# A mixed attention kernel: VectorE's matmul tasks move from the end of a step to its middle

**Profiler page.** One profiled execution on the slowest core, in us unless ns is written; L12 is line 12 of the kernel. 1 busy time (PEld: TensorE's weight loads), 2 busy tenths in 40 slices (PEclk: granted clock), 3 DMA queues, 4 the chain that ended last, 5 costly groups with the idle time before them and its releaser, 6 DMA issues.

```text
span 1347.6 us, 31375 instructions
## 1 busy us (share of the span) xinstructions
PE 1281.1 (95%) x12608; PEld 379.5 (28%) x12608; DVE 1248.7 (93%) x1308; ACT 1170.5 (87%) x2219; POOL 245.0 (18%) x371
## 2 busy tenths in 40 slices
PE   2689999999999999999999999999999999999997
PEld 1222222322222322332222232233222232222223
DVE  6989999999999999999999999999999999999980
ACT  3069998899999899899999989889999989999996
POOL 4150003304301002301330100320430100000010
PEclk8589999999999999999999999999999999999999
DMA  6332233431332332232343222343223323333100
GB/s 172 68 86 58 54 61 63 85 61 42 94 62 50 67 63 58 78 61 47 78 85 61 56 52 59 63 85 61 56 80 62 61 55 63 62 61 62 29 4 17
DMA packets 70805, 85.57 MB, mean 63 GB/s; under 512 B 23844, under 2 KB 42148, under 8 KB 70660
## 3 DMA queue, kind: packets, MB, share of 16 engines
q1 hardware_dynamic: 64960, 69.38, 26.2%
q0 software_dynamic: 4016, 12.98, 3.3%
q10 hardware_dynamic: 1684, 1.20, 0.3%
HBM read 66.21 MB, written 14.68 MB: 60 GB/s over the span
## 4 chain that ended last, share of the span: by engine, by line
PE 78%; DVE 16%; issue 3%; DMA 1%; ACT 1%; POOL 0%; SPq 0%; POOLq 0%; ACTq 0%
PE psum L852 36%; PE psum L832 21%; PE psum L817 14%; DVE neg_max L1117 13%; PE psum L727 2%; PE psum L861 1%; PE psum L732 1%; DMA x_all<-in_x 1%; PE psum L777 1%; PE psum L757 1%; ACT p_exp L667 1%; DVE ug L1056 1%; DMA max_k<-k_parts 0%; PE psum L763 0%; DVE bn_st L930 0%
## 5 line engine op out<-in xcount | busy, mean ns | idle before, releaser
L1117 DVE TENSOR_REDUCE neg_max<-psum 128x1 f32<-128x1024 f32 x1024 | 1177.8, 1214 | 45.4 <-PE psum L817 41.5
L667 ACT ACTIVATE p_exp<-psum 128x512 f32<-128x512 f32 x2048 | 1096.9, 597 | 103.8 <-PE psum L832 58.9
L852 PE MATMUL psum<-p_exp,v_now 128*32 128x256 f32 (+1 forms) x7936 | 649.0, 399 | 5.8 <-issue 4.0
L817 PE MATMUL psum<-max_k,max_q 48*128 48x512 bf16 x2048 | 409.5, 384 | 28.4 <-DVE neg_max L1117 20.9
L832 PE MATMUL psum<-exp_q,exp_k 50*128 50x512 bf16 x2048 | 420.4, 387 | 3.4 <-ACT p_exp L667 2.8
L852 PEld LDWEIGHTS psum<-p_exp,v_now 128*32 128x32 f32 x7936 | 156.6, 108 | 389.8 <-ACT p_exp L667 334.7
L832 PEld LDWEIGHTS psum<-exp_q,exp_k 50*128 50x128 bf16 x2048 | 110.9, 93 | 439.6 <-ACT p_exp L667 370.5
L817 PEld LDWEIGHTS psum<-max_k,max_q 48*128 48x128 bf16 x2048 | 103.0, 94 | 63.1 <-DVE neg_max L1117 41.9
L519 POOL CAST max_rows<-neg_max 128x16 bf16<-128x16 f32 x64 | 12.7, 199 | 472.2 <-DVE neg_max L1117 472.2
L527 POOL TENSOR_TENSOR ctx_all<-heads_sb,sum_inv 128x128 f32<-128x128 f32 x64 | 25.7, 423 | 225.1 <-DVE sum_inv L1124 225.0
L459 POOL COPY v_now<-v_all 128x256 f32<-128x256 f32 x32 | 13.1, 408 | 279.3 <-PE psum L852 279.3
(11 more groups left out here) (101 smaller groups left out, 357.3 us busy)
## 6 DMA issues: line engine op xcount, KB each, us to landing
max_q<-q_parts SPq DMA_DIRECT2D x62, 192.0 KB
max_q<-q_parts SPq DMA_DIRECT2D x62, 128.0 KB
max_k<-k_parts SPq DMA_DIRECT2D x64, 96.0 KB
exp_q<-q_parts SPq DMA_DIRECT2D x64, 96.0 KB
exp_k<-k_parts SPq DMA_DIRECT2D x64, 96.0 KB
max_k<-k_parts SPq DMA_DIRECT2D x64, 64.0 KB
max_q<-q_parts SPq DMA_DIRECT2D x64, 64.0 KB
exp_q<-q_parts SPq DMA_DIRECT2D x64, 64.0 KB
```

The costliest lines, as they stand in the source:

```text
L667: nc.scalar.activation(p_exp[:, s % 2, j, :], score_bank("score", J * s + j), ACT.Exp, scale=SCALE).then_inc(exp_done, 1)
L817: mm = nc.tensor.matmul(dst[:, c * HQ:(c + 1) * HQ], max_q[64 * c:64 * c + KR, mg % 2, 2 * p + h, q0:q0 + 128], max_k[64 * c:64 * c + KR, ...
L852: last = nc.tensor.matmul(pv_bank[32 * j:32 * j + 32, cols], v_rows, p_exp[:, q % 2, j, cols], start=opens, stop=(half == 1 and t == T - 1 ...
L1117: nc.vector.tensor_reduce(neg_max[:, mu % 2, col:col + 1], max_slot("max", n), AX.X, ALU.max, negate=True).then_inc(ring_free, 1)
```

**Timings so far.**

- time, median of 3 runs: 1348.73 us (1347.28 to 1350.12)
- profiled execution: its time / its span: 1349.38 us / 1347.6 us
- TensorE matmuls (PE) busy: 1281.1 us, 95%
- VectorE (DVE) busy: 1248.7 us, 93%
- ScalarE (ACT) busy: 1170.5 us, 87%
- GpSimd (POOL) busy: 245.0 us, 18%
- chain that ended last, by engine: PE 78%, DVE 16%, issue 3%, ACT 1%, DMA 1%

**Reference program.**

```python
def _L0_attn_ref(x, ...):            # 16 heads of 8, key heads shared by two
    q, k, v = x @ Wq, x @ Wk, x @ Wv
    probs = softmax(q4 . k4 * scale)
    a_dot = probs . v4
    sigma_q = elu(q)
    a_mem = (sigma_q @ memory) / (sigma_q @ memory_norm)
    return a_dot * (1 - sigmoid(memory_weight)) + a_mem * sigmoid(memory_weight)

def _L0_ffn_ref(h, ...):             # 16 heads of 8, weights mixed from 8 experts
    gates = softmax(top_k(relu(mean(h) @ gw1.T + gb1) @ gw2.T + gb2, 2))
    q, k, v = (svd_moe(h, Wm, U, S, V, b, gates) for q, k, v)
    ctx = softmax(q . k) . v
    return svd_moe(ctx, oWm, oU, oS, oV, ob, gates)

xn = _layernorm(x)
x = x + _L0_attn_ref(xn, ...) + _L0_ffn_ref(xn, ...)
```

**Change tried.** The task and VectorE's work on it move to right behind the first slot of maxima of the same step, ahead of the first half of the product of probabilities and values. The list by which slots are given out has the task between the step's two slots, so a task now takes the slot that the step's second slot of maxima would have had, and the waits follow: the task waits for the reduction of the previous step's second slot, the step's second slot for that of its first, and the next step's first slot for VectorE's emptying of the task. The work is the same.

```diff
--- before.py
+++ after.py
@@ -276,10 +276,11 @@
         score_ring, slot_ring = [], []
         for s in range(FIRST, LAST):
             u, kt = s // T, s % T
-            if has_max(s):
-                slot_ring += [("max", 2 * (s + LEAD)), ("max", 2 * (s + LEAD) + 1)]
-            if kt == K_DVE and placed(D_ROW, u):
-                slot_ring.append(("task", u))
+            for h in range(2):
+                if has_max(s):
+                    slot_ring.append(("max", 2 * (s + LEAD) + h))
+                if h == 0 and kt == K_DVE and placed(D_ROW, u):
+                    slot_ring.append(("task", u))
             for j in range(J if has_scores(s) else 0):
                 score_ring.append(("score", J * s + j))
                 if j == 1 and kt == K_HEADS and turns_heads(u):
@@ -897,6 +898,15 @@
                     if kt == act_step(u) and placed(A_ROW, u):
                         score_bank_free("task", u)
                         prepare(*placed(A_ROW, u), score_bank("task", u))
+                if kt == K_DVE and placed(D_ROW, u):
+                    slot_free("task", u)
+                    name, part, r = placed(D_ROW, u)
+                    dst = max_slot("task", u)
+                    if name == "out":
+                        out_half(0, r, dst[:, 0:512])
+                        out_half(1, r, dst[:, 512:1024]).then_inc(moe_ready, 1)
+                    else:
+                        prepare(name, part, r, dst)
                 if has_pv(s):
                     pv(s - 1, 0)
                 if has_scores(s):
@@ -906,15 +916,6 @@
                     maxima(s, 1)
                 if has_pv(s):
                     pv(s - 1, 1)
-                if kt == K_DVE and placed(D_ROW, u):
-                    slot_free("task", u)
-                    name, part, r = placed(D_ROW, u)
-                    dst = max_slot("task", u)
-                    if name == "out":
-                        out_half(0, r, dst[:, 0:512])
-                        out_half(1, r, dst[:, 512:1024]).then_inc(moe_ready, 1)
-                    else:
-                        prepare(name, part, r, dst)
 
             pe.wait_ge(exp_done, LAST * J)
             turn_heads(NG - 1, bank(2))
@@ -1137,8 +1138,8 @@
                         work(VECTOR, (v, kt), h, b)
                     if has_max(s):
                         maximum(s, h)
-                if kt == K_DVE and placed(D_ROW, u):
-                    prepare(*placed(D_ROW, u), max_slot("task", u))
+                    if h == 0 and kt == K_DVE and placed(D_ROW, u):
+                        prepare(*placed(D_ROW, u), max_slot("task", u))
                 if kt == 5 and turns_heads(u):
                     invert_sums(u // 2 - 1)
                 if s == LAST - T // 2:
```

**After the run.** The kernel needs nearly the same time, 0.22% more.

| | before | after |
|---|---|---|
| time, median of 12 runs each | 1348.53 us (1347.28 to 1350.12) | 1351.14 us (1350.03 to 1353.78) |
| ratio after / before, 95% interval | | 1.0022 (1.0013 to 1.0031) |
| profiled execution, span | 1347.6 us | 1348.9 us |
| TensorE matmuls / VectorE busy | 1281.1 / 1248.7 us | 1280.0 / 1249.5 us |

What follows compares the result with a forecast made beforehand. The prediction took TensorE to set the pace in the main loop, with VectorE nearly level. Short tasks at -1 us and long tasks at +2 us made about +1 us: 1349.7 us, range 1346 to 1353.5.

Steps and rivals of the forecast that it cites:

- Long tasks lose 2 to 3 us: At three "out" and three to six "memory" tasks, TensorE newly stalls for its slot: 0.3 to 0.45 us each.
- Part of it is hidden where VectorE sets the pace: The 2 to 3 us lost at "out" and "memory" is partly hidden later, where VectorE sets the pace; +2 us remains.
- Short tasks gain 0.1 us each, 1 us in all: At some 9 to 12 short tasks, TensorE waits 0.25 instead of 0.36 us: 1 us gained at most.
- the second maxima fill VectorE's gap, 0.25 us in 21 tasks: Behind each task, if VectorE's gaps set the pace: 0.25 us gained, 1343.5 us; faster by over 0.2% got 0.16.

**Why the forecast had the sign right and the size too small.**

**The cause.** Moving VectorE's 21 tasks to the middle of the step made the kernel 2.6 us slower (1.0022, 1.0013 to 1.0031) because TensorE came to six of them, three "out" (2.05 us of matmuls each) and three second halves of "memory" (1.16 us), 0.54 us before their slot was free. At the end of the step half a product of probabilities and values (0.57 us from one instruction group to the next) ran between the last maxima and the task, and covered that wait; in the middle the task stood straight behind the maxima, and the product queued behind the stalled task. With only these six moved, the stretch that holds the tasks (from the 59th to the last of VectorE's 1024 reductions) grew by 2.69 us in the trace, as with all 21 (2.68 us); with only the other 15 moved it changed by -0.18 us. With all 21 moved, but half a product put in front of each on TensorE, the loss was gone (0.9990, 0.9982 to 0.9999). So the rotation of the slots and VectorE's new order cost nothing themselves.

The forecast was the sum of +2 us for the long tasks and -1 us for the short ones. Both terms were too low, so the errors added up: the runs gave about +2.7 and -0.2 us. The range, 1346 to 1353.5 us, held the time by its width; the outcome, slower by over 0.2%, had been given 0.27, and a change too small to tell 0.57.

**Long tasks lose 2 to 3 us: right in kind, with other shares.** The forecast gave a new stall of 0.25 to 0.5 us to three "out" and to three to six "memory" tasks, 2 to 3 us together. All six stalls are 0.54 us, 3.2 us together: the estimate placed the first maxima of the step with "out" at 458.4 us by the spacing at "hidden", and the trace before has them at 458.23. Each second "memory" task costs that in full (0.55 us, 1.65 us in all). "Out" costs 0.34 to 0.37 us (about 1.1 us in all), since before the change TensorE also waited for VectorE behind "out", by its weight loads 0.23 us each time (0.7 us in all): by the starts of TensorE's maxima, its delay of 0.54 us falls to 0.42 at the next step's second maxima and to about 0.36 in the four steps behind. The first half of "memory" costs nothing: VectorE is idle for 0.3 us just before it, so its slot is free in time. Together that is 2.7 us.

**Part of it is hidden where VectorE sets the pace: true of "out" alone, by about 0.2 us each (0.55 us in all).** What is left of the delay there is only late to show. Behind "out" VectorE has a backlog and its reductions start on time for several steps. Before the change they ran on without a gap, thirteen in a row:

```profile
463.58 14.80 DVE L1117 TENSOR_REDUCE neg_max<-psum 128x1 f32<-128x1024 f32 x13
```

After it, the backlog ran out after ten, when TensorE did the transposes of the next task for ScalarE (L721), and VectorE waited:

```profile
461.60 11.40 DVE L1118 TENSOR_REDUCE neg_max<-psum 128x1 f32<-128x1024 f32 x10
...
471.47 0.66 PE L721 MATMUL psum<-ident,xn 128*128 128x128 f32 x4
...
473.27 4.62 DVE L1118 TENSOR_REDUCE neg_max<-psum 128x1 f32<-128x1024 f32 x4 [0.28 <-PE psum L818]
```

**Short tasks gain 0.1 us each, 1 us in all: this term failed most.** The forecast took TensorE's wait behind a short task for its price: 0.36 us at "hidden" before, an estimated 0.25 us in front of the second maxima after. That wait was 0.33 us, and it is not the price. The price is the turn-round in which VectorE stands idle until the freed slot has been filled again; with two slots a short task costs one such gap wherever it stands (at "hidden" 0.45 us before and 0.38 us after, beside VectorE's 0.2 us of work on the task). The next step's reductions start within 0.03 us of where they did, and all 15 other tasks together gain about 0.2 us. Even this little does not come from TensorE's wait: with all tasks in the middle behind half a product, TensorE waited 0.36 us at "hidden" as before the change, and the reductions behind it were still 0.02 us early. What had gone in that run, as in the kernel after, is a line of VectorE's waits before the change, which puts the end of 8 gaps down to GpSimd's pass over the maxima; that this is the gain was not shown:

```profile
DVE neg_max L1117 <- POOL max_rows L521: 3.1, 8, 0.4
...
163.99 1.23 DVE L1117 TENSOR_REDUCE neg_max<-psum 128x1 f32<-128x1024 f32 x1 [0.45 <-POOL max_rows L521]
```

**The rival, "the second maxima fill VectorE's gap, 0.25 us in 21 tasks" (1343.5 us): did not happen.** VectorE's gap in front of "out" is 1.08 us in either place, because it waits for 2.05 us of matmuls that nothing else of VectorE's overlaps beyond one reduction.

The reduction sets the scale of these waits: one of 128x1024 values takes 1.21 us by itself and 1.14 us in a row of thirteen, and TensorE's round of 1.13 us per slot is nearly as long. The Trainium skill lists tensor_reduce as an operation without a faster mode, and tensor_tensor as one without it when it reads PSUM, in "VectorE: DVE Perf Modes", section "The perf-mode tier table"; the trace agrees so far that the tensor_tensor of "out", with as many values from PSUM, takes 1.22 us.

**What to carry to other kernels.**

When two engines hand a pair of buffers back and forth at nearly the same pace, an extra use of a buffer should be written behind work that does not need the buffer, at least as long as the usual wait (here 0.57 us of products for 0.54 us of wait). Before counting a wait that vanishes as a gain, look for the turn-round that causes it: 0.54 us at "logits" moved from one side of the task to the other and the time stayed. And a stall that does not delay the next results may still be paid a few steps later, once the backlog of the other engine has run out.

**What was not expected of the hardware.**

Nothing in the durations: matmuls and reductions took the same in the two traces (TensorE's matmuls 1281.1 and 1280.0 us in all, VectorE 1248.7 and 1249.5 us).

The granted clock differed a little, 0.978 of full speed before and 0.980 after, in the start of the kernel. It stood at half (1.2 GHz) until 70.2 us in the trace before and until 68.2 us in the trace after, and then rose to full (2.4 GHz). TensorE had been busy for 16.2 of the 28 us from 35 to 63 us in both, and without a gap from 63.4 us on. The first reduction behind the rise started at 70.57 us before and at 69.63 us after, though the program is the same there.

Notable is how exactly executions repeat once the start is taken off. With only the six tasks moved, their six places account for all but 0.01 us of the 2.69 us by which the distance from the 59th to the last reduction, 1187 us, changed. The stretch ahead of the 59th reduction differed by 1.4 us between the traces before and after. So a change of 0.2% is read better from paired instructions than from spans.
